# Two attentions in one program: where the mixings between them run

### Which function is being tuned?

```python
def ffn(x, W_r, W_k, W_v, mu_r, mu_k):          # "mixing"
    x_prev = concatenate([zeros, x[:, :-1, :]], axis=1)
    xr = mu_r * x + (1.0 - mu_r) * x_prev
    xk = mu_k * x + (1.0 - mu_k) * x_prev
    return sigmoid(xr @ W_r) * (square(relu(xk @ W_k)) @ W_v)

x = x + attention_a(ln(x))   # 16 heads of 8, full softmax, @ Wo.T + bo
x = x + ffn(ln(x), ...)
x = x + attention_b(ln(x))   # 16 heads of 64, causal, ghost in the denominator
x = x + ffn(ln(x), ...)
```

### What was edited?

Both attentions and all mixings are one program. A mixing is now an object for each batch, cut into single operations that name their bank. Layer norms have an order of their own. The drain of the first attention holds mixings 0 and 1, the first one's start lying in the last full step, and the second attention's first layer norm and projections. Mixing 2 runs in pairs 0 to 2, mixing 3 in pairs 1 to 6, and the last transposes, output product and addition of the first attention in pair 0. ReLU and square of mixings 0 and 1 go from ScalarE to VectorE and GpSimd. The last layer's four mixings stand at the end of the same program.

```diff
+LN_ORDER = [(0, b) for b in range(B)] + [(1, 0), (1, 1), (2, 0), (1, 2), (1, 3)] \
+    + [(2, b) for b in range(1, B)] + [(3, b) for b in range(B)]
...
+    def rectified(self, dve, bank):
+        c, k = self.c, self.k
+        dve.wait_ge(c.k_ps, k + 1)
+        dve.wait_ge(c.kact_ok, k)
+        dve.tensor_scalar(self.relu_k, c.ps[:, bank, :], 0.0, None, ALU.max).then_inc(c.k_relu, 1)
+
+    def squared(self, engine):
...
# tensor, the drain
+                mix[0].keys(pe, 1)
+                segment(s, 2)
+                turn_maxima(s - 1)
+                mix[0].receptance(pe, 0)
+                segment(s, 3)
+                times_values(s - 2, 2)
+                mix[0].values(pe, 1)
+                segment(s, 4)
+                mix[1].turn_input(pe, 0)
...
+                segment(s, 0)
+                mix[1].keys(pe, 1)
+                pe.wait_ge(c.n_free, n_done("O", s - 3))
+                ln_tensor(c, pe, 2, 0, 2)
+                segment(s, 1)
+                times_values(s - 2, 1)
+                mix[1].receptance(pe, 0)
+                segment(s, 2)
+                pe.wait_ge(c.xn_lo_ok, B + 1)
+                pe.wait_ge(c.wb_low, 3)
+                project_b(0, 0, 2, c.qb_ps)
+                segment(s, 3)
+                times_values(s - 2, 2)
+                mix[1].values(pe, 1)
+                segment(s, 4)
+                pe.wait_ge(c.qb_lo, 1)
+                project_b(0, 1, 2, c.kb_ps)
+                times_values(s - 2, 3)
+                pe.wait_ge(c.t_free, t_done("T", T_SEGS - 1, 1))
+                turn_output(s - 2)
+                pe.wait_ge(c.gated_ok, 2)
+                pe.wait_ge(c.r_tanh, 2)
# tensor, the pairs
                 scores(n, 0)
+                if n == 0:
+                    pe.wait_ge(c.oa_sb, STEPS)
+                if n == 4:
+                    pe.wait_ge(c.xt_ok, B)
...
                 if following:
+                    project_b(n + 1, 0, 7, c.qb_ps)
+                if n == 1:
+                    pe.wait_ge(c.n_free, n_done("W", B - 1))
+                    mix[2].turn_input(pe, 6)
+                if n == 2:
+                    mix[2].values(pe, 6, shared=True)
...
                 scores(n, 1)
+                if n == 0:
+                    turn_batch(B - 1)
...
                 scores(n, 2)
+                if n == 1:
+                    mix[2].keys(pe, 6)
...
                 scores(n, 3)
+                if n == 0:
+                    output_product(B - 1)
+                if n == 1:
+                    mix[2].receptance(pe, 6, shared=True)
...
+                if 3 <= n < 7:
+                    pe.wait_ge(c.kb_lo, n + 2)
+                if n == 3:
+                    mix[3].turn_input(pe, 7)
+                if n == 4:
+                    mix[3].keys(pe, 7)
+                if n == 5:
+                    mix[3].receptance(pe, 7)
+                if n == 6:
+                    mix[3].values(pe, 7)
# build
-        attention_a(c, d)
-        attention_b(c, out)
-        last_mixing(c, 1, out)
+        attention(c, d, out)
```

More of the change, by code:

```diff
@@ L59, in nth @@
     return max(b * per + n, 0)
+LN_ORDER = [(0, b) for b in range(B)] + [(1, 0), (1, 1), (2, 0), (1, 2), (1, 3)] \
+    + [(2, b) for b in range(1, B)] + [(3, b) for b in range(B)]
+LN_AT = {key: n for n, key in enumerate(LN_ORDER)}
 class Chip:
@@ L303, in ln_tensor @@
 def ln_tensor(c, pe, l, b, bank):
-    k = l * B + b
+    k = LN_AT[(l, b)]
     for t in range(TILES):
@@ L334, with __init__ @@
 class Mixing:
[L335 to L340, removed]
-        else:
-            flat = c.v_a[:].rearrange("p b t h d -> p (b t h d)")
-            at = [n * S for n in range(7)]
+    def __init__(self, c, f, b):
+        self.c, self.b, self.l, self.k = c, b, 2 * f + 1, f * B + b
+        self.f, self.ln = f, LN_AT[(2 * f + 1, b)]
+        if self.k < 2:
+            flat, first = c.probs[:].rearrange("p s n -> p (s n)"), 10 * CAUSAL
+        else:
+            flat, first = c.v_a[:].rearrange("p b t h d -> p (b t h d)"), 0
@@ L360, in key_and_receptance, with turn_input, keys @@
-    def key_and_receptance(self, pe, b):
-        c, ps, k = self.c, self.c.ps, self.f * B + b
+            [flat[:, first + n * S:first + (n + 1) * S] for n in range(7)]
+    def turn_input(self, pe, bank):
+        pe.wait_ge(self.c.r_tanh, self.k)
+        ln_tensor(self.c, pe, self.l, self.b, bank)
+    def keys(self, pe, bank):
+        c, k = self.c, self.k
         pe.wait_ge(c.gated_ok, k)
         pe.wait_ge(c.xk_ok, k + 1)
-        pe.matmul(ps[:, 1, :], c.wk[:], self.xk, start=True, stop=True).then_inc(c.k_ps, 1)
+        pe.matmul(c.ps[:, bank, :], c.wk[:], self.xk, start=True, stop=True).then_inc(c.k_ps, 1)
@@ L365, in key_and_receptance, with receptance @@
+    def receptance(self, pe, bank, shared=False):
+        c, k = self.c, self.k
+        pe.wait_ge(c.xt_ok, k + 1)
         pe.wait_ge(c.xr_ok, k + 1)
-        pe.wait_ge(c.xt_ok, k + 1)
+        if shared:
+            pe.wait_ge(c.kact_ok, k + 1)
         for t in range(TILES):
-            mm = pe.matmul(ps[:, 0, t * P:(t + 1) * P], self.xr[:, t * P:(t + 1) * P], c.wr[:],
-                           start=True, stop=True)
+            tok = slice(t * P, (t + 1) * P)
+            mm = pe.matmul(c.ps[:, bank, tok], self.xr[:, tok], c.wr[:], start=True, stop=True)
@@ L370, in key_and_receptance, with values, statistics @@
         mm.then_inc(c.r_ps, 1)
-    def statistics(self, dve, b):
+    def values(self, pe, bank, shared=False):
+        c, k = self.c, self.k
+        pe.wait_ge(c.kact_ok, k + 1)
+        if shared:
+            pe.wait_ge(c.r_tanh, k + 1)
+        for t in range(TILES):
+            tok = slice(t * P, (t + 1) * P)
+            mm = pe.matmul(c.ps[:, bank, tok], self.k_act[:, tok], c.wv[:], start=True, stop=True)
+        mm.then_inc(c.v_ps, 1)
+    def statistics(self, dve):
         if self.f == 0:
-            dve.wait_ge(self.c.n_free, n_done("W", b))
+            dve.wait_ge(self.c.n_free, n_done("W", self.b))
@@ L376, in statistics @@
         else:
[L377 to L410, removed]
@@ L425, in activations, with gate, add @@
         act.activation(self.k_act, self.relu_k, ACT.Square).then_inc(c.kact_ok, 1)
+    def gate(self, dve, bank):
+        c, k = self.c, self.k
+        dve.wait_ge(c.r_tanh, k + 1)
+        dve.wait_ge(c.v_ps, k + 1)
+        dve.wait_ge(c.f_added, k)
+        dve.scalar_tensor_tensor(out=self.gated, in0=self.tanh_r, scalar=1.0, in1=c.ps[:, bank, :],
+                                 op0=ALU.add, op1=ALU.mult).then_inc(c.gated_ok, 1)
+    def add(self, dve):
+        c, k = self.c, self.k
+        dve.wait_ge(c.gated_ok, k + 1)
+        x_b = c.x_res[:, self.b * TILES:(self.b + 1) * TILES, :]
+        dve.scalar_tensor_tensor(out=x_b, in0=self.gated.rearrange("p (t d) -> p t d", t=TILES),
+                                 scalar=0.5, in1=x_b, op0=ALU.mult, op1=ALU.add).then_inc(c.f_added, 1)
@@ L433, in store @@
[L433 to L468, removed]
+        act.activation(self.tanh_r, c.ps[:, bank, :], ACT.Tanh, scale=0.5).then_inc(c.r_tanh, 1)
@@ L531, in t_done, with attention @@
     return T_COUNT[key] + 1
-def attention_a(c, d):
+def attention(c, d, out):
     nc, ps = c.nc, c.ps
     LAST = STEPS - 1
+    ALL = B * PAIRS
+    UNITS_OF_PAIR = 2 * TILES
+    flat = c.probs[:].rearrange("p s n -> p (s n)")
+    mix = [Mixing(c, f, b) for f in range(2) for b in range(B)]
     def head_rows(j):
@@ L569, in turned_of, with part, p_at, p_rows @@
         return n, n // SEGS, 2 * (at % 2), at // 2
-    mix = Mixing(c, 0)
+    def part(n, which):
+        return c.stack[:, 4 * ((n + 1) % 2) + which, :]
+    def p_at(n, a):
+        at = (2 * (n % 3) + a) * CAUSAL
+        return flat[:, at:at + CAUSAL]
+    def p_rows(n, i):
+        at = 2 * (n % 3) * CAUSAL
+        return flat[:, at:at + 2 * CAUSAL].rearrange("p (a n) -> p a n", a=2)[:, :, ROW_AT[i]:ROW_AT[i + 1]]
+    def pt_at(n, a):
+        at = (6 + 2 * (n % 2) + a) * CAUSAL
+        return flat[:, at:at + CAUSAL]
+    def out_at(p):
+        if p == PAIRS - 1:
+            return c.pre[:, 0, :]
+        at = 10 * CAUSAL + p * S
+        return flat[:, at:at + S]
+    def unit_columns(u):
+        return COL_AT[UNITS[u][0]], sum(TILES - k for k in UNITS[u]) * P
+    def unit_bank(a, u):
+        return 4 + (3 * a + u) % 2
+    VALUE_STEPS = (0, 1, 2, 4)
+    OUT_STEP = 3
+    def values_before(n):
+        b, p = divmod(n, PAIRS)
+        return 2 * TILES * b + 2 * sum(1 for v in VALUE_STEPS if v < p)
+    def values_for(n):
+        b, p = divmod(n, PAIRS)
+        return 2 * TILES * b + (TILES if p < PAIRS // 2 else 2 * TILES)
+    def value_tile(v):
+        return v % TILES, v % (2 * TILES) // TILES
+    def wait(engine, sem, count):
+        if count > 0:
+            engine.wait_ge(sem, count)
     with nc.Block() as block:
@@ L576, in n_slot @@
             def n_slot(*key):
-                if key in TAIL_N:
```

(285 more changed lines are left out.)

720 lines of the change are left out of this document (255 added, 465 removed).

### What does the profiler show before the change?

The page is one execution under the profiler, slowest core; times in us unless marked ns, Lnnn a source line. Parts: engine busy times, 40 slices in busy tenths (PEclk is TensorE's granted clock), DMA queues, the critical chain, the costliest instruction groups (busy, mean ns, idle before and its releaser), DMA issues. The chain is left out here.

```text
span 692.7 us, 11898 instructions
## 1 busy us (share of the span) xinstructions
PE 627.6 (91%) x4032; PEld 361.5 (52%) x4032; DVE 502.0 (72%) x1365; ACT 423.2 (61%) x1037; POOL 294.7 (43%) x294
## 2 busy tenths in 40 slices
PE   3889999999998875789999999999999999999794
PEld 2433444434433334456656675556675566765473
DVE  4778888888898445587787857877658787577644
ACT  2048878888887752466666646666547667466321
POOL 5565784563520201055455325545235635244300
PEclk9559999999999987799999999999999999999897
DMA  8000000000000000000000000000000000000011
GB/s 268 13 1 1 1 1 2 0 1 1 1 1 1 1 0 1 0 1 1 1 1 2 0 2 1 1 1 1 1 1 2 1 1 1 1 1 1 0 31 31
DMA packets 8204, 6.68 MB, mean 10 GB/s; under 512 B 1232, under 2 KB 7632, under 8 KB 8016
## 3 DMA queue, kind: packets, MB, share of 16 engines
q1 hardware_dynamic: 7568, 5.85, 2.8%
q10 hardware_dynamic: 576, 0.07, 0.1%
HBM read 4.87 MB, written 1.05 MB: 9 GB/s over the span
## 5 line engine op out<-in xcount | busy, mean ns | idle before, releaser
L1547 POOL TENSOR_TENSOR probs<-probs,inv_b 128x256 f32<-128x256 f32 (+3 forms) x128 | 156.9, 1258 | 196.5 <-DVE inv_b L1352 196.5
L1466 ACT ACTIVATE probs<-ps,neg_max_b 128x128 f32<-128x128 f32 (+3 forms) x256 | 132.8, 525 | 124.9 <-DVE neg_max_b L1333 124.9
L791 DVE TENSOR_REDUCE neg_max<-ps 128x1 f32<-128x512 f32 x256 | 162.9, 685 | 25.6 <-PE ps L626 22.4
L912 ACT ACTIVATE probs<-ps 128x512 f32<-128x512 f32 x256 | 140.9, 613 | 36.6 <-PE ps L633 36.3
L1333 DVE CUSTOM_DVE_ANT_0 ps<-ps,causal_mask 128x128 f32<-128x128 f32 (+3 forms) x256 | 120.7, 513 | 23.0 <-PE ps L1148 22.5
L1173 PE MATMUL ps<-ident,probs 128*128 128x128 f32 x640 | 96.6, 281 | 1.2 <-ACT probs L1473 0.9
L1148 PE MATMUL ps<-stack 64*128 64x128 f32 (+3 forms) x768 | 95.8, 357 | 1.7 <-DVE stack L1320 1.7
L1173 PEld LDWEIGHTS ps<-ident,probs 128*128 128x128 f32 x640 | 70.0, 141 | 48.9 <-ACT probs L1473 24.9
L1187 PE MATMUL ps<-probs,v_b 128*64 128x256 f32 (+3 forms) x512 | 91.0, 459 | 1.6 <-issue 1.3
L626 PE MATMUL ps<-stack,q_stack 32*128 32x512 f32 x256 | 77.0, 529 | 9.0 <-DVE neg_max L791 7.2
L1148 PEld LDWEIGHTS ps<-stack 64*128 64x128 f32 x768 | 59.0, 190 | 46.5 <-issue 37.7
(11 more groups left out here) (136 smaller groups left out, 894.4 us busy)
## 6 DMA issues: line engine op xcount, KB each, us to landing
v_b<-in_wb SPq DMA_DIRECT2D x1, 1536.0 KB, 8.7
x_res<-in_x SPq DMA_DIRECT2D x4, 256.0 KB, 5.1
out<-x_res SPq DMA_DIRECT2D x4, 256.0 KB, 2.5
bvb<-in_bvb SPq DMA_DIRECT2D x1, 512.0 KB, 6.1
wob<-in_wob SPq DMA_DIRECT2D x1, 512.0 KB, 7.1
probs<-in_wka SPq DMA_DIRECT2D x1, 256.0 KB, 3.5
probs<-in_wqa SPq DMA_DIRECT2D x1, 256.0 KB, 3.8
ident<-in_ident ACTq DMA_DIRECT2D x1, 64.0 KB, 2.9
```

The lines of the kernel that those rows point to most:

```text
L791: dve.tensor_reduce(c.neg_max[:, s % 2, j + a, qt:qt + 1], ps[:, n_bank(("N", s, i, a)), :], AX_X, ALU.max, negate=True).then_inc(c.n_free, 1)
L912: act.activation(probs(j + a, kt), ps[:, t_bank(("T", n, a)), :], ACT.Exp, scale=SCALE_A)\
L1466: act.activation(p_at(n, a)[:, ROW_AT[i]:ROW_AT[i] + w], ps[:, 2 * (i % 2) + a, 0:w], ACT.Exp, scale=-1.0, bias=c.neg_max_b[:, h, i:i + 1] ...
L1547: pool.tensor_tensor(p_rows(n, i), p_rows(n, i), c.inv_b[:, :, i:i + 1].broadcast_to([P, 2, w]), ALU.mult).then_inc(c.p_normal, 1)
```

### How fast was the old version?

| | value |
|---|---|
| time, median of 3 runs | 692.44 us (692.11 to 694.37) |
| the profiled execution's own time | 694.45 us |
| its span | 692.7 us |
| mean granted TensorE clock | 0.945 |
| busy: PE, DVE, ACT, POOL | 627.6, 502.0, 423.2, 294.7 us |

### What happened to the run time?

Run time went down by 1.1%.

The changed kernel took 685.94 us (median of 6 runs, 682.6 to 690.07), the kernel before 694.35 us (6 runs, 692.11 to 694.78). The ratio is 0.9893 with a 95% interval of 0.9847 to 0.9939: about 8 us faster, where 20 were forecast. The profiled execution took 683.65 us, its span is 681.9 us against 692.7, so it shows 10.8 us of gain.

The account below looks back on a forecast made before the run. It took a serial stretch to delay the second attention and TensorE to bound its pairs. 28 us earlier start, less 10 given back, plus 1 for better fed pairs and 1 at the end, gave 20 us: 672.5 us, range 665 to 682.

Parts of the forecast that it names:

- What bounds the passage, and the direction: Between the attentions: drain, output product, program boundary, fourth mixing, layer norm and first projections run serially; faster by over 0.3%: 0.95.
- First scores 28 us earlier: Start of the second attention: its first scores come at about 255 instead of 283.32, 28 us earlier.
- Two mixings and the output product cost 10 us: Second attention's pairs: mixings cost TensorE 8, transposes and output product 2; slack takes 3, bank waits add 3; net 10 back.
- The clock: Early pairs of the second attention, run at a clock of 0.56 before, may be better fed: 1 us won.
- One microsecond at the end: Kernel's end: the last mixing's transposes waited 3.93 us; without the program boundary perhaps 1 us of it goes.
- Sum: Whole kernel: 28 - 10 + 1 + 1 = 20 us faster, 672.5 us predicted.

### Why was the prediction right in direction and wrong in size?

The main cause: of the 26.2 us by which the second attention started earlier, 16.8 went again in its first eight pairs of heads (97.12 us against 80.28), and 10.25 of those in one, the second pair, 19.65 us long against 9.40. There the third mixing's chain (the mixing of batch 2) stood in TensorE's in-order queue. With the third and fourth mixings left out that pair took 9.65 us. With both still there, but the third's receptance and value products moved one pair on and GpSimd's normalising held back until VectorE's mixing operations were done, it took 9.94 us, the eight pairs 88.43, and the kernel 680.18 us against 684.5 for the changed kernel on the same chip.

- **What bounds the passage, and the direction: right.** The serial stretch with the output product, the fourth mixing and the first projections was named, and the kernel became faster, ratio 0.9893.
- **First scores 28 us earlier: nearly right.** They came 26.2 us earlier (257.08), and between 23.3 and 27.3 us earlier in all the profiles of the new order.
- **Two mixings and the output product cost 10 us, 3 taken by slack in the first two pairs, 3 added as waits at shared banks: this step failed.** The mixings were priced by their products, with 3 us for all waits at shared banks; in the second pair alone TensorE stood 6.3 us before two of the third mixing's products. Idle time there was counted as room for the third mixing's instructions. It is waiting inside the pair's own chain of scores, maxima and exponentials on engines that take work in order, and the mixing added a second chain through the same queues, whose pieces were not ready when their turn came. TensorE's key product waited 2.68 us for VectorE. Its receptance product waited 3.58 us until ReLU and square were done, which ScalarE does behind the pair's last exponentials; its own input had been written 6.3 us before it began, but it shares a bank with the key product. A bank of its own for it was not tried. TensorE was busy 11.82 of 19.65 us.

  The two mixings cost 18.1 us in the pairs (97.12 less the 79.01 without them). The fourth, spread as one product per pair, cost 5.8 us in pairs 3 to 6, where 4 us of products and some waits had been reckoned: that was near the right price. The third, with three of its four products in one pair, cost 12.3 to 13.3. With the third's receptance and value products a pair later and GpSimd held back, the two cost 9.4 us together (88.43 less 79.01). The eight pairs were then 8.2 us longer than before the change (88.43 less 80.28), where the forecast had 9. The second pair, with the transposes and the key product in it, took 9.94 us at a clock of 1.00, against 9.65 at 0.82 without them: the room was there, for pieces whose input was ready. The output product cost little: pair 0 was 1.65 us shorter than before with it inside, but at a granted clock of 1.00 against 0.58, and what slack alone took up was not measured.
- **A term that was missing: VectorE beside GpSimd.** The mixing's difference and xk operation each read two operands from SBUF and ran while GpSimd normalised the first pair: 1.35 and 2.27 us. With GpSimd held back they took 0.69 and 0.75. In the kernel before these operations never ran beside that normalising and took 0.66 to 0.75; a warning stood in its trace all the same, for the last layer's first layer norm scaled x in 2.20 us while GpSimd normalised, and in 1.11 where it did not. The Trainium skill, page "SBUF — State Buffer", section "SBUF: two separate sides", says that GpSimd and a VectorE operation with two SBUF inputs lock each other out of a shared pair of ports. The 1.35 and 2.27 us of the two operations agree in that, and so do the maxima, which read one operand from PSUM and took 0.42 and 0.46 us for 256 columns beside the same normalising, and 0.42 and 0.47 without it.
- **The clock: wrong in part.** One microsecond was to come from better fed early pairs. Pair 0 did run at full clock, but in the second pair the clock fell around the first long wait (0.71 over 270 to 280 us, TensorE busy 4.34 of 10), so that the receptance product took 2.05 us instead of 1.1. Moving the tail and holding GpSimd back together kept it at 1.0; neither did alone (0.87 and 0.73). The clock falls in this pair without the two mixings too (0.82, and 0.82 in the kernel before), so not these waits alone bring it down. The clock is the smaller part of the pair's 10 us: 5.9 us are idle time of TensorE and 4.4 busy time, and of the latter the mixing's transposes, key and receptance products would take about 2.8 at full clock (0.66, 1.10 and 1.05), which leaves some 1.6 us for slower products (an estimate from these rows). Two profiles of the changed kernel had 0.74 and 0.83 in the pair and took 19.65 and 19.51 us.
- **One microsecond at the end: the number came out, but not by the boundary.** From the last pair's start to the end the changed kernel took 1.9 us less (62.67 against 64.55). The wait of the last mixing's transposes hardly changed (3.63 for 3.93), since add, statistics, power and normalising still stand in line there. In three further profiles with the same instructions in this stretch it took 64.36, 64.10 and 64.31 us, only 0.2 to 0.5 less than before. What sets them apart in the windows is the granted clock 16 to 24 us behind the last pair's start. The changed kernel, then the one that differs from it only in holding GpSimd back in the second pair (stretch, length, busy PE, PEld, DVE, ACT, POOL, clock, DMA, GB/s):

```profile
635.23:643.23 8.00, 6.93 (x47) 4.68 (x47) 5.87 (x18) 3.13 (x6) 2.91 (x3) 1.00 0.00 0
```

```profile
632.00:640.00 8.00, 6.92 (x33) 3.81 (x34) 5.88 (x18) 1.79 (x3) 2.92 (x3) 0.79 0.00 0
```

By these three profiles the boundary's going is worth 0.2 to 0.5 us. The rest of the 1.9 goes with where the clock fell; the forecast had not reckoned with that, and that its number came out is luck.
- **Sum.** -26.2 + 16.8 - 1.9 + 0.5 in the other pairs = -10.8 us in the profiled executions. The medians differ by 8.4 us, because the changed kernel spreads more (681.13 to 691.28 us over all its runs, with the mean clock between 0.961 and 0.944, where before had 692.11 to 694.78), and its profiled executions were of the quicker ones.

### What carries over to other kernels?

Idle time inside a dependent chain is room only for pieces whose inputs are ready and whose bank is free when their turn in the in-order queue comes. Price a moved piece by its links (what it waits for, on which engine that stands behind what), not by its products, and leave a stage between two links that depend on each other or share a bank. Such a mixing cost 5.8 us with one product per pair and 12.3 to 13.3 with three in one pair; with its products divided over two pairs and VectorE not held up, it and the spread one together cost 9.4. Before putting VectorE work into a stretch, look whether GpSimd is busy there, and take the durations from a stretch where both ran.

### What did the runs show of the hardware that was not expected?

VectorE operations with two SBUF operands took two to three times as long beside GpSimd (0.69 to 1.35 us, 0.75 to 2.27), and GpSimd's four operations 5.35 instead of 4.90 us. The fourth mixing's difference met the next normalising as well (GpSimd busy from 309.20 to 314.10 us) and took 1.67 us; the two operations behind it, begun after GpSimd's end, took 0.75 each:

```profile
312.98 1.67 DVE L405 TENSOR_TENSOR v_a<-xt 128x512 f32<-128x512 f32 x1
314.69 0.75 DVE L411 SCALAR_TENSOR_TENSOR v_a<-v_a,mu,xt 128x512 f32<-128x512 f32 x1
```

The granted clock fell in the first attention's last step in six of seven profiles of the new order, with TensorE busy about 9 of 10 us. From the windows of the changed kernel, and of the one in which GpSimd was held back, whose program is the same up to there:

```profile
220.00:230.00 10.00, 9.04 (x40) 2.98 (x40) 7.68 (x16) 6.35 (x12) 5.63 (x8) 0.66 0.00 0
```

```profile
220.00:230.00 10.00, 8.84 (x50) 2.95 (x51) 7.83 (x15) 6.90 (x13) 5.45 (x7) 1.00 0.00 0
```

In the second profile it fell later, at 248 to 252 us (0.57). First scores came between 256.03 and 260.02 us, and which of these an execution gets is part of the spread of its time. In the profile of the kernel before it stayed at 1.00 from 200 to 248 us and fell after that. What brings the clock down at 222 us in one execution and not in another of the same instructions stays open.
